# The last stage takes two batches at once on the two row halves of TensorE, and the router weights are divided by their sum in the attention stage

## What was changed

The combine stage now handles batches 2i and 2i+1 together: the router rows of the even batch lie on partitions 0 to 63 and those of the odd batch on 64 to 127, `expert_rows` likewise, and each product of a pair goes to its own PSUM bank. VectorE adds two banks with one instruction of 768 elements for each partition (four products), and the image tokens of four batches with one. Seven of the eight pairs of router rows, b2 and the expert rows are loaded in the experts block; the eighth pair is loaded in the combine block, since its room holds `xsT` until then. Stores are issued by SP and ACT in place of GpSimd. In the attention stage the exponentials are now multiplied by the reciprocal of their sum before TensorE transposes them, so TensorE waits for `eC_scaled` in place of `eC_in`, and the norms are split in two parts around the router's sums. The removed body of `combine` is left out below, as it stands above.

```diff
--- before.py
+++ after.py
@@ -187,7 +187,6 @@
         c.ones_bd = c.const[:, C_ONES:C_ONES + 2 * D]
         c.h = sb("h", [P, NT, H])
         c.h_img = sb("h_img", [NI, B, H])
-        c.rsum = sb("rsum", [P, B, TT + 1])
         c.late_room = sb("late_room", [P, 2 * NE * 2 * B])
         c.xsT = c.late_room[:, 0:3 * (NE // 2) * B].rearrange("p (t n b) -> p t n b", t=3, n=NE // 2)
         c.V = sb("V", [P, B, PAIRS, D])
@@ -234,6 +233,12 @@
         names = ("w1_in", "w2_in", "first", "second")
         c.w1_in, c.w2_in, c.first, c.second = ([sem(f"ex_{n}_{u}") for u in range(2)] for n in names)
         c.b1, c.b1_in = sb("ex_b1", [P, F]), sem("ex_b1_in")
+        c.Y = c.V[:].rearrange("p b k d -> p (b k d)").rearrange("p (i h) -> p i h", h=H)
+        spare = c.landk[:].rearrange("p b k m -> p (b k m)")
+        room = c.late_room
+        c.CT = [room[:, 1536 + N * i:1536 + N * i + N] for i in range(4)] + [spare[:, N * i:N * i + N] for i in range(3)] + [room[:, 0:N]]
+        c.b2 = room[:, 1536 + 4 * N:1536 + 4 * N + H]
+        c.ct_in, c.b2_in, c.y_in = sem("co_ct_in"), sem("co_b2_in"), sem("co_y_in")
         c.w1 = [sb("ex_w1_0", [P, G // 2, 3 * F])]
         c.w2 = [sb("ex_w2_0", [P, G, FC, H])]
         with ExitStack() as work:
@@ -1254,11 +1259,12 @@
         return ps[:, banks[R_.at[product][0]], :]
 
     q_in, kl_in, zb_in = sem("at_q_in"), sem("at_kl_in"), sem("at_zb_in")
-    cleared, room_cleared = sem("at_cleared"), sem("at_room_cleared")
+    cleared = sem("at_cleared")
     shifted, exp_in = sem("at_shifted"), sem("at_exp_in")
     h_in, den_in, ln_in = sem("at_h_in"), sem("at_den_in"), sem("at_ln_in")
     normed, xn_in = sem("at_normed"), sem("at_xn_in")
-    d_shift, eD_in, c_shift, eC_in, d_scale = (sem("at_" + n) for n in ("d_shift", "eD_in", "c_shift", "eC_in", "d_scale"))
+    names = ("d_shift", "eD_in", "c_shift", "eC_in", "eC_scaled", "d_scale")
+    d_shift, eD_in, c_shift, eC_in, eC_scaled, d_scale = (sem("at_" + n) for n in names)
     dve_done, gp_done, c_stored = sem("at_dve"), sem("at_gp"), sem("at_c_stored")
 
 
@@ -1330,7 +1336,6 @@
             keys(1)
             for q in range(2):
                 ch.link(nc.gpsimd.memset(c.b1[M * q + 32:M * q + M], 0.0))
-            nc.gpsimd.memset(c.rsum[:], 1.0).then_inc(room_cleared, 1)
             with gp.Fori(0, B - 2) as b:
                 ch.enter(b, AT_GP)
                 values(b + 1)
@@ -1450,7 +1455,7 @@
                 R_.wait_free(te, "xs", b + 1)
                 R_.claim(te, "xsT", b + 1)
                 R_.claim(te, "eCT", b + 1)
-                te.wait_ge(eC_in, b + 1)
+                te.wait_ge(eC_scaled, b + 1)
                 for k in range(3):
                     nc.tensor.transpose(one("xsT")[:, P * k:P * k + P], xs[:, k], c.ident)
                 nc.tensor.transpose(one("xsT")[0:NE, 3 * P:3 * P + NI], eC[0:NI, TT, :], c.ident[0:NI, 0:NI]).then_inc(R_.full("xsT"), 1)
@@ -1694,11 +1699,18 @@
                     ch(nc.vector.bn_aggr(mv[0:n, k, :], stats[0:n, k, :]))
                 ch.wait()
 
-            def norms(b):
+            def norms_begin(b):
 
                 ch.link(nc.vector.tensor_scalar(t1[:], mv[:, :, 1], 1e-24, 1e-29, ALU.mult, ALU.add))
                 ch.link(nc.vector.scalar_tensor_tensor(v192[:], mv[:, :, 1], float(H), t1[:], ALU.mult, ALU.max))
-                rsqrt(nc, ch, rn[:], t1[:], v192[:])
+                for j in range(2):
+                    rsqrt_step(nc, ch, rn[:], t1[:], v192[:], j)
+
+            def norms(b):
+
+                for j in range(2, RSQRT_STEPS):
+                    rsqrt_step(nc, ch, rn[:], t1[:], v192[:], j)
+                ch.wait()
                 nc.vector.scalar_tensor_tensor(shift[:], mv[:, :, 0], -1.0, rn[:], ALU.mult, ALU.mult).then_inc(normed, 1)
 
             def tail2(b):
@@ -1723,9 +1735,11 @@
                 ve.wait_ge(eC_in, b + 1)
                 ch(nc.vector.tensor_reduce(sumC[:, 0:TT], eC[:, 0:TT, :], AX.X, ALU.add))
                 ch.link(nc.vector.tensor_reduce(sumC[0:NI, TT:TILES], eC[0:NI, TT:TILES, :], AX.X, ALU.add))
-                at = c.rsum[:, bass.ds(b, 1), :].rearrange("p b k -> p (b k)")
-                ch(nc.vector.reciprocal(at[:, 0:TT], sumC[:, 0:TT]))
-                ch(nc.vector.reciprocal(at[0:NI, TT:TILES], sumC[0:NI, TT:TILES]))
+                ch(nc.vector.reciprocal(negC[:, 0:TT], sumC[:, 0:TT]))
+                ch.link(nc.vector.reciprocal(negC[0:NI, TT:TILES], sumC[0:NI, TT:TILES]))
+                nc.vector.tensor_tensor(eC[:, 0:TT, :], eC[:, 0:TT, :], negC[:, 0:TT].unsqueeze(2).to_broadcast([P, TT, NE]), ALU.mult)
+                nc.vector.tensor_tensor(eC[0:NI, TT:TILES, :], eC[0:NI, TT:TILES, :],
+                                        negC[0:NI, TT:TILES].unsqueeze(2).to_broadcast([NI, 1, NE]), ALU.mult).then_inc(eC_scaled, 1)
 
             def tail5(b):
                 R_.wait_full(ve, "xsT", b + 1)
@@ -1759,9 +1773,12 @@
                 if router:
                     tail3(i - 1)
                 if tail:
+                    norms_begin(i)
+                if router:
+                    tail4(i - 1)
+                if tail:
                     norms(i)
                 if router:
-                    tail4(i - 1)
                     tail5(i - 1)
                 if front_:
                     out_img(i + 1)
@@ -1775,7 +1792,6 @@
             out_img(0)
             out(0, 0)
             out(1, 0)
-            ve.wait_ge(room_cleared, 1)
             turn(0, router=False)
             with ve.Fori(1, B - 1) as i:
                 ch.enter(i - 1, AT_DVE)
@@ -1833,10 +1849,16 @@
                 for u in range(2):
                     load_experts(sp, c, t, i + 1, u)
                     store(i, u)
+            for i in range(B // 2 - 1):
+                sp.dma_start(c.CT[i], c.c_dram[2 * i:2 * i + 2].rearrange("b n t -> (b n) t")).then_inc(c.ct_in, 16)
+            for q in range(2):
+                sp.dma_start(c.b2[M * q:M * q + M], t["L0_ffn_b2"]).then_inc(c.b2_in, 16)
             for u in range(2):
                 store(turns - 1, u)
             for u in range(2):
                 sp.wait_ge(ys_out[u], DMA + 16 * G * turns)
+            for q in range(2):
+                sp.dma_start(c.Y[M * q:M * q + M], c.y_dram[:, q:B:2, :]).then_inc(c.y_in, 16)
 
         @block.gpsimd
         def _(gp):
@@ -1910,92 +1932,108 @@
 
 def combine(nc, c, t, sb, sem):
 
...
+    Y = c.Y
+    y_full, full, added = sem("co_y_full"), sem("co_full"), sem("co_added")
+    last_ct, tiles_stored, rest_stored = sem("co_last_ct"), sem("co_tiles_stored"), sem("co_rest_stored")
     ps = c.psum
...
     turns = B // 2
+    W = 2 * H
+
+    def tile_unit(i, part):
+        return 5 * (i // 2) + 2 * (i % 2) + part
+
+    def image_unit(g):
+        return 5 * g + 4
+
+    def banks(n):
+        return ps[:, 2 * (n % 4):2 * (n % 4) + 2, 0:W]
 
     with nc.Block() as block:
         @block.sync
         def _(sp):
...
+            sp.dma_start(c.CT[turns - 1], c.c_dram[B - 2:B].rearrange("b n t -> (b n) t")).then_inc(last_ct, 16)
+            for i in range(turns):
+                sp.wait_ge(added, tile_unit(i, 0) + 1)
+                for q in range(2):
+                    dst = t["out"][2 * i + q, NI:NI + 2 * P, :].rearrange("(k p) h -> p k h", p=P)
+                    sp.dma_start(dst, c.h[:, TT * (2 * i + q):TT * (2 * i + q) + 2, :]).then_inc(tiles_stored, 16)
+            sp.wait_ge(tiles_stored, 16 * B)
 
         @block.tensor
         def _(te):
...
+            def claim(n):
+                if n >= 4:
+                    te.wait_ge(added, n - 3)
+
+            def tiles(i, part):
+                n = tile_unit(i, part)
+                claim(n)
+                for k in range(2):
+                    c0 = NI + P * (2 * part + k)
+                    for q in range(2):
+                        rows = slice(M * q, M * q + M)
+                        last = nc.tensor.matmul(banks(n)[:, q, H * k:H * k + H], c.CT[i][rows, c0:c0 + P], Y[rows, i, :],
+                                                start=True, stop=True)
+                last.then_inc(full, 1)
+
+            def images(g):
+                n = image_unit(g)
+                claim(n)
+                for k in range(2):
+                    for q in range(2):
+                        rows = slice(M * q, M * q + M)
+                        last = nc.tensor.matmul(banks(n)[0:NI, q, H * k:H * k + H], c.CT[2 * g + k][rows, 0:NI], Y[rows, 2 * g + k, :],
+                                                start=True, stop=True)
+                last.then_inc(full, 1)
+            te.wait_ge(c.ct_in, 16 * (turns - 1))
+            te.wait_ge(last_ct, 16)
+            for i in range(turns):
+                te.wait_ge(y_full, 1 if i == 0 else 2)
+                tiles(i, 0)
+                tiles(i, 1)
+                if i % 2:
+                    images(i // 2)
+
+        @block.scalar
+        def _(sc):
+            for i in range(turns):
```

(41 more changed lines are left out.)

## The computation

```python
h = concatenate([tokens(x), text_embedding(...)], axis=1)          # (16, 528, 192)
h = h + attention(layernorm(h))                                    # landmarks, pseudo-inverse
x = layernorm(h)
xn = l2norm(x, axis=2)
phin = scale * l2norm(phi, axis=0)
logits = einsum('bmd,dnp->bmnp', xn, phin)                         # n = 64 experts, p = 1
d = softmax(logits, axis=1)
c = softmax(logits.reshape(b_, m_, n_ * p_), axis=-1).reshape(b_, m_, n_, p_)
xs = einsum('bmd,bmnp->bnpd', xn, d)
hid = gelu(einsum('bnpd,ndh->bnph', xs, w1) + b1, approximate=False)   # 768 hidden
ys = einsum('bnph,nhd->bnpd', hid, w2) + b2
y = einsum('bnpd,bmnp->bmd', ys, c)
return h + y
```

## Baseline

| what | value |
|---|---|
| measured time, median of 3 runs | 1737.89 us (1735.11 to 1749.91) |
| profiled execution, its own time | 1735.84 us |
| its span in the trace | 1734.2 us |
| mean granted TensorE clock | 0.872 of full speed |
| busy of TensorE in the products of combine, 160 records | 57.7 us |
| busy over the whole span: PE, PEld, DVE, ACT, POOL | 1399.7, 950.8, 1072.2, 763.6, 552.8 us |

### Its profile

The page is one execution under the profiler, slowest core; times in us unless marked ns, Lnnn a source line. Parts: engine busy times, 40 slices in busy tenths (PEclk is TensorE's granted clock), DMA queues, the critical chain, the costliest instruction groups (busy, mean ns, idle before and its releaser), DMA issues. The chain is left out here.

```text
span 1734.2 us, 38457 instructions
## 1 busy us (share of the span) xinstructions
PE 1399.7 (81%) x13448; PEld 950.8 (55%) x13448; DVE 1072.2 (62%) x3104; ACT 763.6 (44%) x1546; POOL 552.8 (32%) x577
## 2 busy tenths in 40 slices
PE   5067888888887888799997889888898977667668
PEld 3055666656655666599994545455454543333245
DVE  4758677788888776466664767677676751001035
ACT  2135455565555554355553565656656551101000
POOL 3477766577777650022201101101010000000013
PEclk9569688899999889899998999999999987888865
DMA  5022122122221210100003000100000006888823
GB/s 104 21 66 66 49 58 62 51 66 64 64 62 53 62 49 17 36 16 9 22 22 139 26 19 16 31 16 28 19 20 27 16 6 248 360 356 335 357 88 134
DMA packets 45273, 141.37 MB, mean 82 GB/s; under 512 B 9013, under 2 KB 20890, under 8 KB 40986
## 3 DMA queue, kind: packets, MB, share of 16 engines
q1 hardware_dynamic: 29426, 108.29, 17.1%
q0 software_dynamic: 14592, 31.67, 6.7%
q10 hardware_dynamic: 1176, 0.25, 0.1%
HBM read 118.89 MB, written 21.28 MB: 81 GB/s over the span
## 5 line engine op out<-in xcount | busy, mean ns | idle before, releaser
L714 PE MATMUL psum<-lm_k,lm_ql 128*128 128x512 f32 x192 | 109.4, 653 | 43.0 <-ACT lm_p L862 43.0
L671 PE MATMUL psum<-lm_hnT,late_room 96*128 96x288 f32 (+1 forms) x384 | 135.0, 517 | 9.8 <-ACT lm_hnT L784 9.8
L1866 PE MATMUL psum<-ex_w,ex_xg 64*32 64x512 f32 (+1 forms) x768 | 85.9, 587 | 45.8 <-DMA ex_w<-in_L_ffn_w 40.6
L671 PEld LDWEIGHTS psum<-lm_hnT,late_room 96*128 96x128 f32 x384 | 93.0, 250 | 40.7 <-ACT lm_hnT L784 14.2
L1905 DVE COPY ex_hT<-psum 128x768 f32<-128x768 f32 x16 | 15.3, 958 | 159.2 <-PE psum L1876 159.2
L862 ACT ACTIVATE lm_p<-psum,lm_small 128x576 f32<-128x576 f32 x96 | 71.2, 742 | 81.5 <-DVE lm_small L969 81.4
L1644 DVE TENSOR_REDUCE at_neg<-psum 128x12 f32<-128x768 f32 (+1 forms) x80 | 76.0, 951 | 39.9 <-PE psum L1358 35.0
L1898 ACT ACTIVATE ex_hs<-psum 128x768 f32<-128x768 f32 x16 | 13.0, 812 | 182.5 <-PE psum L1866 182.5
L1357 PE MATMUL psum<-at_kl,at_qb 128*128 128x512 f32 (+1 forms) x160 | 85.6, 617 | 7.4 <-DMA at_qb<-q_rows 5.1
L1533 ACT ACTIVATE at_e<-at_e 128x768 f32<-128x768 f32 (+1 forms) x80 | 67.0, 837 | 55.8 <-DVE at_e L1645 54.7
L1137 PE MATMUL psum<-pi_r,pi_q 64*64 64x80 f32 (+1 forms) x2304 | 83.9, 226 | 4.7 <-DVE pi_r L1189 4.7
(11 more groups left out here) (291 smaller groups left out, 3576.2 us busy)
## 6 DMA issues: line engine op xcount, KB each, us to landing
ex_w<-in_L_ffn_w SPq DMA_DIRECT2D x32, 2304.0 KB, 12.6
q_rows<-lm_q SPq DMA_DIRECT2D x16, 528.0 KB, 2.7
at_qb<-q_rows SPq DMA_DIRECT2D x16, 528.0 KB, 3.5
out<-h POOLq DMA_DIRECT2D x16, 384.0 KB, 2.9
attn_rows<-lm_x SPq DMA_DIRECT2D x16, 192.0 KB
pi_x_in<-attn_rows SPq DMA_DIRECT2D x16, 192.0 KB, 2.5
router_rows<-at_CT SPq DMA_DIRECT2D x16, 132.0 KB, 2.3
co_CT<-router_rows SPq DMA_DIRECT2D x16, 132.0 KB, 2.5
```

The lines of the kernel that those rows point to most:

```text
L671: last = nc.tensor.matmul(ps[:, bank(product), 0:width], c.wT[:, e, lo:lo + P], hnT[:, e, c0:c0 + width], start=(e == 0), stop=(e == 1))
L714: nc.tensor.matmul(ps[:, bank(product), 0:512], ql[:, 2 * p:2 * p + 2, :], src[:, 0:512], start=True, stop=True)
L1866: last = nc.tensor.matmul(hid[u][R32 * j:R32 * j + R32, c0:c0 + n], x, w, start=(k == 0), stop=(k == 3))
```

## Forecast, written ahead of the run

TensorE was taken to bound combine at the low clock. From 1737.9 us, combine's 30 off and attention's 13 added gave 1721, lowered to 1718 for an even chance of a clock rise; range 1700 to 1741.

## On the chip

Run time went down by 1.4%.

The changed kernel takes 1715.37 us (median of 4 runs, 1712.41 to 1719.49), the kernel before 1736.68 us in the same comparison (1735.11 to 1749.91): ratio 0.9857, 95% interval 0.981 to 0.9904. That is 21.3 us less by the medians, and about 25 by the ratio. The profiled execution took 1719.49 us, its span in the trace is 1716.9 us.

What follows compares the result with a forecast made beforehand.

Steps and rivals of the forecast that it cites:

- TensorE bounded the last stage: Combine stage: TensorE is the bound, busy 20.00 of 20 us at clock 0.50, its 160 records filling 57.7 us.
- pairs overlap: Combine: two products on different row halves overlap; 40 pair steps take 28.8 us, put down as 30.
- The clock: Combine: twice the active rows may lift the clock to full speed, saving another 7 us; even chance.
- VectorE as the new bound at the high clock: Combine: VectorE's 20 additions take 19 us; at full clock VectorE and the stores bound the stage at about 23.
- Loads ahead and the stores: Combine: loading rows ahead and shorter issues at the end may give 2 us.
- the sum: Whole kernel: 1737.9 - 30 + 13 = 1721 us, lowered to 1718 for the even chance of a clock rise.
- Attention: Attention stage: TensorE's router transposes start some 0.9 us later each turn, awaiting divided weights; 15 turns lose about 13 us.

## Review

### Why the prediction was right, and where its terms were off

The measured time, 1715.4 us, lies 2.6 us under the predicted 1718. The main cause of the gain is that in the last stage two products of 64 rows on different row halves of TensorE run at the same time, and that with both halves in use the granted clock goes from 0.50 to 1.00. The stage took 76.2 us from the last expert row to the end and takes 34.1. With both products of a pair on the same half, and all else of the change in place, it took 66.7 us, at a clock of 0.50 throughout. Against it stands the attention stage, 16.5 us longer.

- **That TensorE bounded the last stage, and that pairs overlap: right.** The forecast was that TensorE, full for 20.00 of 20 us, is the bound, and that products on different row halves overlap. A record (half of a float32 product) took 0.33 us with the pairs on one half and 0.169 us on two, both at the low clock: a factor of 1.95, although both halves use all columns. At 0.33 us 160 records are 53 us, at 0.169 they are 27: the overlap gives some 26 us of 42. This is an estimate from the two rates, since the clock rises before the products end. The Trainium skill says it in TensorEngine Tiling (Array Packing), under Key Properties: "Different tiles can execute LdWeights and Matmul in parallel"; the two rates agree with that.
- **The clock: given even odds, and it rose.** It was 0.52 over the 6 us in which products begin and 1.00 over the next 15. From the 27 us that the low clock would need to the 20.2 us from the first product to the last addition are 7 us, as forecast. The Trainium skill, TensorE: Matmul & The Clock Gate, in its Part 1, has it that "the default state is throttled, and activity releases the throttle". The products on both halves agree with it. Those on one half are where the measurement decides: TensorE was busy for 20.00 of 20 us there, and the granted clock stayed at 0.50.
- **VectorE as the new bound at the high clock: right in size.** I had put 19 us for its 20 additions; they are 18.1 us busy (14.4 and 3.7), and VectorE is busy for 14.78 of the last 15 us. The Trainium skill, TensorEngine Tiling (Array Packing), warns of it under PSUM Bottleneck: "After 4× TensorE speedup, PSUM copy may become bottleneck"; here that bound came at the fourfold rate, 0.36 to 0.09 us a record. With one addition for each product the stage took only 2.6 us more: TensorE's rate made the gain, not the larger addition.
- **Loads ahead and the stores: 2 us forecast, 4.2 measured.** From the start of the last copy of expert rows to the first product were 11.6 us and are 10.7: the two transfers that are left are still waited for. From the end of the last addition to the end of the span were 6.5 us and are 3.1, with stores from SP and ACT in place of GpSimd. Which of queue, size or order makes that isn't separated.
- **A term that the sum lacked: records that run closer.** With both products of a pair on one half the 160 records filled 52.8 us, where they filled 57.7 before the change, at the same clock of 0.50. These 5 us of the 42 are neither overlap nor clock. The larger additions, the separate PSUM banks and the loads ahead are all in that kernel; which of them does it is open.
- **Attention: right in sign and place, a little low.** I forecast that TensorE's router transposes would wait 0.9 us longer in each turn for the divided weights, 13 us in all; a turn takes 1.2 us more and the stage 16.5, and with this part alone in the kernel before the time rose by 14 to 16 us (1741.7 to 1757.2). The idle time ahead of TensorE's router transposes rose by 0.69 us (1.28 to 1.97), not 0.9: the weights are ready 2.55 us after VectorE begins to subtract the maximum (1164.33 to 1166.88), where the prediction had 2.95 (1180.45 to 1183.4). What the sum lacked is 0.5 us a turn of slower products: in two turns of three more of TensorE's work falls on the low clock, and it is busy for 27.65 and 28.35 us in place of 27.25. That this is due to the longer gap is likely, since with the combine part alone, and so without it, all turns are 30.7 us again. But with the wait moved behind two of the three transposes the idle time was 1.4 us, ten of twelve turns took 30.8 to 31.3 us, and two still took 32.5; the median, 1719.2 us, was no better. The turns of 32.5 us are those that begin inside a stretch at 0.50 of twice the usual length; what selects them stays open.
- **The sum came out well partly because its misses cancel.** By the traces combine gave 42 where 30, or 37 with the clock, was said, and attention took 16.5 where 13 was said. That makes -26; the profiled execution shows -17.3, the medians -21.3 and the ratio of the runs about -25. In the traces the difference lies ahead of attention, in code that the change doesn't touch: there the six other traces reach attention's first product between 924.8 and 933.9 us, and the kernel before at 924.3. Why this part varies isn't known, nor whether it is where the medians lose their 4 us: that the time came out within 3 us of the forecast is in part luck.

### What to carry over

When a product uses 64 of 128 rows, look at the granted clock as well as the busy share: here TensorE, 100% busy at 0.50, had two factors in hand, the idle half and the clock that rose once it was used. Then ask at once what bounds the stage at the new rate (here VectorE, at 0.87 us for each four products). Before moving a small division to an earlier stage, see in the timeline what waits for the value there: here a division that lay behind TensorE's products in one stage became 0.6 us of products on VectorE, behind sums and reciprocals that nothing had waited for, and 1.2 us of each turn in another.

### What the runs showed of the hardware

- The granted clock didn't rise in 53 us of unbroken products on 64 rows (records of 0.33 us, 0.50 throughout), and rose some 5 us after the first product when the same products alternated between the two row halves.
- With a gap of 1.28 us ahead of a few short transposes all turns but the first were alike, 30.7 us with a mean clock of 0.94. With one of 1.97 us they were 31.4, 32.5 and 31.8 us in a steady cycle, in the changed kernel and again with the attention part alone.
- Additions of 128x192 from PSUM in a row take 0.27 us each, and one of 128x768 takes 0.87, so that four small ones cost only 0.2 us more.
